# Writing out a two-pass loop so that waits compare with constants, and ordering mask products behind score products

## The chip, the cores and the metric

One core of a Trainium2 chip runs the kernel. The metric is the device time of one execution in microseconds, lower is better. The core has five engines with queues of their own, each of which runs the instruction list written for it: TensorE (PE, with its weight loads as PEld), VectorE (DVE), ScalarE (ACT), GpSimd (POOL) and SyncE (SP, which here only issues transfers). They meet through semaphores: an instruction waits until a semaphore has reached a value, and an instruction that ends adds one to another.

## The reference

Four gated layers on x, float32, shape (4 sequences, 512 tokens, 128). Each layer is a cross-attention with a context of 77 rows and a feed-forward part, both behind a layer norm and added to x with a factor tanh(gate):

```python
x = x + jnp.tanh(g_xattn[i]) * xattn_i(_layernorm(x), ctx_1024, ...)
x = x + jnp.tanh(g_ffn[i]) * ffn_i(_layernorm(x), ...)
```

The kernel numbers the eight parts 0 to 7. Part 0 is a 16-head attention with normed queries and keys, 1 a plain two-layer network, 2 an attention of 8 heads over the 512 tokens and the 77 context rows together, 3 a mixture of 8 experts with the two best kept, 4 a 16-head attention with rotary positions, 5 a small network run three times over x, 6 a 16-head attention with a mask over the 77 keys, 7 a mixture of 8 experts kept up to a summed share of 0.8. Part 6 is the one where the order of products changes:

```python
scores = jnp.einsum('bhqd,bhkd->bhqk', Q, K) * scale
scores = jnp.where(mask == 0, -1e9, scores)
attn = jax.nn.softmax(scores, axis=-1)
```

## The kernel before

The four sequences are worked in two passes ("pairs") of two sequences each. Everything of a pass stays on the chip: x of both sequences, the weights, and the intermediate tiles. The order of the work is written once, by `schedule()`, as a list of steps (`scores`, `less_max`, `hidden`, `expert_out` and some forty more kinds) with their arguments. Each engine's program walks this one list and emits its own share of each step. A step of TensorE fills one of six PSUM slots (S0 and S1 of two banks, T0, T1, G0, G1 of one); another engine reads it out and frees it.

Ahead of the passes stands a prologue: loads, the folding of some weight products on TensorE, constants on VectorE and ScalarE. Then each engine runs its list inside a hardware loop of two turns: `with pe.Fori(0, PAIRS) as pair` (L998), the same for ScalarE (L1212), GpSimd (L1279) and VectorE (L1659), each with `it[0] = pair`, and on SyncE a loop of one turn over `pair_moves` with the last turn written behind it (L640). The list inside is emitted once and the engine jumps back to its start.

Waits go through the class `Signal`. `mark(event)` counts the increments of a semaphore as the list is emitted and remembers at which count each event stands; `at(event)` gives the pair (semaphore, value) to wait for; `value(n)` adds what earlier turns have counted, `it * total + n`. On TensorE `take(i)` (L652) waits until slot i is free and `read(i, event)` (L657) until the reader of an earlier slot is done, so many a step has two waits or three. The program is built twice; the second build knows the counts of the first.

The first step of a pass on VectorE is `norm_stats(0, 0)`, four bn_stats over x of the first sequence (L1306), then their variance (L1310, L1312); GpSimd raises it to the power -1/2 (L1224), VectorE makes the normed tile xn (L1330), TensorE transposes it (L697), ScalarE copies it out, and the query products of part 0 follow (L663 is the helper that issues all products but the transposes). The last step of a pass is `expert_out(7, 1, 7)`, four scalar_tensor_tensor on VectorE (L1427).

In `scores` (L742), for parts 4 and 6, a unit is one tile of 128 tokens by 8 heads. It has two products of 128x308 for two groups of four heads, into the two banks of a slot. In part 6 each is followed by a second product that adds the mask, `ident_r` times `barred` in the type float32r, into the same bank. The other products are float32 and stand in the trace as two records each; the transposes and those in float32r stand as one. A run has 32 units of part 6.

Of the kernel before, what the change touches and what calls it, by code (L numbers as in the profile page):

```python
# [18 lines left out]
PAIRS, NS = 2, 2  # L19
NT = L // 128  # L20
KEYS = 77
# [34 lines left out]
def columns(parts):  # L56
    at, out = 0, {}
    for name, n in parts:
        out[name] = (at, n)
        at += n  # L60
    return out, at

class Signal:
# [9 lines left out]

    def mark(self, *event):
        self.n += 1
        assert event not in self.seen
        self.seen[event] = self.n
        return self.sem, 1

    def at(self, *event):
        return self.value(self.order.get(event, 1) + self.credit)

    def value(self, n):
        it = self.it[0]
        return (self.sem, it * self.known.get("total", 0) + n)

S0, S1, T0, T1, G0, G1 = range(6)
# [1 line left out]
TILES0 = [(s, k) for s in range(NS) for k in (4, 0, 1, 2, 3)]  # L91
# [280 lines left out]
def program(nc, dram, known):  # L372
    steps = schedule()
    it = [0]
    signals = {}
    with ExitStack() as ctx:
        def sb(name, shape, dt=F32):
            return ctx.enter_context(nc.sbuf_tensor(name, shape, dt))
# [8 lines left out]
        for gname, parts in W_GROUPS:  # L387
            cols, total = columns(parts)
# [21 lines left out]
        barred = sb("barred", [128, NT, 4 * KEYS], mybir.dt.float32r)  # L410
        ident_r = sb("ident_r", [128, 128], mybir.dt.float32r)
# [58 lines left out]
        kbd = [arenaD[:, 1280 * s:1280 * s + 16 * KEYS].rearrange("p (h k) -> p h k", h=16) for s in range(NS)]  # L470
# [22 lines left out]
        def slot(i, cols=None, p=128, at=0, p0=0):  # L493
            base = 1024 * i if i < 2 else 2048 + 512 * (i - 2)
            cols = cols if cols is not None else (1024 if i < 2 else 512)
            return psum[p0:p0 + p, base + at:base + at + cols]
# [61 lines left out]
        def tensor_did(*event):  # L558

            for i in range(6):  # L560
                if event in known[f"filled_{i}"]:
                    return filled[i].at(*event)
            return unknown(filled[0], event)

        def reader_did(*event):

            for i in range(6):
                if event in known[f"filled_{i}"]:
                    return free[i].at(*event)  # L570
            return unknown(free[0], event)

# [25 lines left out]
        @block.sync  # L598
        def _(sp):
            def load_x(s, at):  # L600
                sp.dma_start(x[:, s, :, :].rearrange("p t d -> p (t d)"), dram["x"][:, bass.ds(at * (NS * L) + s * L, L)])\
                    .then_inc(loaded_x[s].sem, 16)

            def load_context(at):
                sp.dma_start(ctx_pad[:, :, PAD:PAD + KEYS],
                             dram["ctxT"][:, bass.ds(at * (NS * KEYS), NS * KEYS)].rearrange("p (s k) -> p s k", s=NS))\
                    .then_inc(loaded_ctx.sem, 16)
                sp.dma_start(ctx_rows[:].rearrange("p s d -> p (s d)"),
                             dram["ctx"][:, bass.ds(at * (NS * 128), NS * 128)]).then_inc(loaded_ctx.sem, 16)

            def pair_moves(pair, last):

                it[0] = pair

                sp.wait_ge(*tensor_did("proj", 0, 1, NT - 1))
                sp.dma_start(moe[:], dram["w_moe1"]).then_inc(loaded_moe.sem, 16)

                sp.wait_ge(*reader_did("out", 3, 1, E - 1))
                sp.dma_start(moe[:], dram["w_moe3"]).then_inc(loaded_moe.sem, 16)
                if not last:  # L620

                    sp.wait_ge(*tensor_did("val", 6, 1))
                    load_context(pair + 1)
                for s in range(NS):
                    sp.wait_ge(*reader_did("out", 7, s, E - 1))
                    sp.dma_start(dram["out"][:, bass.ds(pair * (NS * L) + s * L, L)],
                                 x[:, s, :, :].rearrange("p t d -> p (t d)")).then_inc(stored[s].sem, 16)
                    if not last:
                        sp.wait_ge(stored[s].sem, pair * 16 + 16)
                        load_x(s, pair + 1)  # L630

            load_x(0, 0)
            load_context(0)
            sp.dma_start(vec[:], dram["vec"]).then_inc(loaded_small.sem, 16)
            sp.dma_start(rows[:], dram["rows"]).then_inc(loaded_small.sem, 16)
            sp.dma_start(mask[:], dram["mask"]).then_inc(loaded_small.sem, 16)
            for i in range(3):
                sp.dma_start(moe[:, 2048 * i:2048 * i + 2048], dram[f"w_folds{i}"]).then_inc(loaded_folds[i].sem, 16)
            load_x(1, 0)
            with sp.Fori(0, PAIRS - 1) as pair:  # L640
                pair_moves(pair, False)
            pair_moves(PAIRS - 1, True)
            it[0] = 0
            for s in range(NS):
                sp.wait_ge(stored[s].sem, 16 * PAIRS)
# [3 lines left out]
        def _(pe):  # L649
            used = [0] * 6  # L650

            def take(i):  # L652

                used[i] += 1
                pe.wait_ge(*free[i].value(used[i]))

            def read(i, *event):  # L657

                if event not in known[f"filled_{i}"]:
                    pe.wait_ge(*reader_did(*event))  # L660

            def mm(out, lhsT, rhs, start=True, stop=True, shared=False):
                return nc.tensor.matmul(out, lhsT, rhs, start=start, stop=stop, skip_group_check=shared)  # L663
# [78 lines left out]
            def scores(l, s, hf, t, i):  # L742
                if l == 0:
                    read(i, "tq", s, 3, 1)
                else:
                    pe.wait_ge(*(rotated.at(l, s) if l == 4 else reader_did("q", l, s)))
                    pe.wait_ge(*heads_ready.at(l, s))
                take(i)
                if l == 0:

                    for j in range(4):
                        m = 4 * hf + j
                        last = mm(slot(i, 2 * KEYS, at=512 * (j // 2) + 2 * KEYS * (j % 2)),
                                  qT0[s][:, m, t * 128:(t + 1) * 128], kbd0[s][:, m, :, :].rearrange("p r k -> p (r k)"))
                else:
                    for r in range(2):
                        h = 4 * (2 * hf + r)
                        last = mm(slot(i, 4 * KEYS, at=512 * r), rot[s][:, 0, t * 128:(t + 1) * 128],
                                  kbd[s][:, h:h + 4, :].rearrange("p j k -> p (j k)"), stop=l == 4)
                        if l == 6:  # L760
                            last = mm(slot(i, 4 * KEYS, at=512 * r), ident_r[:, :], barred[:, t, :], start=False)
                last.then_inc(*filled[i].mark("sc", l, s, hf, t))

            def turn_probs(l, s, hf, t, k, r, i):
# [230 lines left out]
            pe.wait_ge(consts_ready.sem, 6)  # L995
            pe.wait_ge(loaded_small.sem, 16 * NSMALL)
            fold()
            with pe.Fori(0, PAIRS) as pair:  # L998
                it[0] = pair
                for kind, args in steps:  # L1000
                    if kind in parts:
                        parts[kind](*args)
# [4 lines left out]
        def _(act):  # L1007
# [25 lines left out]
            def head_norm(s, k, i):  # L1033
                p = KEYS if k == 4 else 128
                act.wait_ge(*filled[i].at("q0", s, k))
                if prev_sq[0] is not None:

                    act.wait_ge(*hsum_ready.at(*prev_sq[0]))
                prev_sq[0] = (s, k)
                f(sq[0:p, :], slot(i, 1024, p), ACT.Square).then_inc(*squares.mark(s, k))  # L1040
# [7 lines left out]
            prev_sq = [None]  # L1048
# [160 lines left out]
            act.wait_ge(fold_kept.sem, 8)  # L1209
            for i in (S0, S1, T0, T1, G1):  # L1210
                act.sem_inc(free[i].sem, 1)
            with act.Fori(0, PAIRS) as pair:  # L1212
                it[0] = pair
                for kind, args in steps:
                    if kind in parts:
                        parts[kind](*args)
# [4 lines left out]
        def _(pool):  # L1221
# [54 lines left out]
            pool.memset(ctx_pad[:, :, 0:PAD], 0.0)  # L1276
            pool.memset(ctx_pad[:, :, PAD + KEYS:], 0.0).then_inc(consts_ready.sem, 1)
            pool.wait_ge(consts_ready.sem, 6)
            with pool.Fori(0, PAIRS) as pair:  # L1279
                it[0] = pair  # L1280
                for kind, args in steps:
                    if kind in parts:
                        parts[kind](*args)
# [4 lines left out]
        def _(dve):  # L1288
# [365 lines left out]
            for n, l in enumerate(BIASED):  # L1654
                last = v.tensor_scalar(gbias[:, n, :], W["bias"][:, 128 * n:128 * n + 128], gates_t[:, l:l + 1], None, ALU.mult)
            last.then_inc(spread.sem, 1)
            dve.sem_inc(free[G0].sem, 1)
            dve.wait_ge(spread.sem, 4)
            with dve.Fori(0, PAIRS) as pair:  # L1659
                it[0] = pair  # L1660
                for kind, args in steps:
                    if kind in parts:
                        parts[kind](*args)
# [113 lines left out]
```

## Time and profile before

| what | value |
|---|---|
| median of 3 runs | 1489.48 us (1487.14 to 1491.35) |
| the profiled execution: its time, its span | 1490.01 us, 1488.2 us |
| mean granted TensorE clock over the span | 0.979 |
| TensorE busy, products and weight loads | 1388.7 us (93%), 1133.2 us (76%) |
| VectorE, ScalarE, GpSimd busy | 776.7, 746.8, 142.5 us |
| instructions executed | 26260 |

Busy time counts an engine's own instructions; register, branch and semaphore instructions are not in it, though some views list them, under the engine's name with a q. The first pass runs from about 30 us (28 us on VectorE) to about 754 us, the second from there to the end. Durations of products overlap, since the engine works on several at once: the time from one start to the next is what a product costs in a row of them.

### The profile page before, as it was taken

To read this page: it belongs to the slowest core of one execution; us is meant where nothing else is said; L and a number is where in the kernel's file an instruction comes from. 1 tells how busy PE (TensorE), PEld (TensorE's weight loads), DVE (VectorE), ACT (ScalarE), POOL (GpSimd) and SP (SyncE) were. 2 spreads that over 40 slices of the span, in tenths; PEclk is the share of its full clock that TensorE was granted. 3 is DMA by queue.
4 is the path that set the end of the run, shared out by engine and by line. 5 is a ranking of instruction groups with operands and counts; after the bars stand their busy time and mean duration, and the time that the engine had idled before them with its cause. 6 is when DMAs were issued, how large, how long until landed. Compare 5 with 4: busy or idle time off the path is not lost.

```text
span 1488.2 us, 26260 instructions
## 1 busy us (share of the span) xinstructions
PE 1388.7 (93%) x8852; PEld 1133.2 (76%) x8852; DVE 776.7 (52%) x2083; ACT 746.8 (50%) x1526; POOL 142.5 (10%) x131
## 2 busy tenths in 40 slices
PE   6898999999999988999978899999999998898998
PEld 5686577777998766879947866777789887577898
DVE  4784544554434746643256835445544456475532
ACT  3763455555543454444447635555555435544543
POOL 1054000000000001000011610000000100020000
PEclk9999999999999999989989999999999999999999
DMA  5002000000002000000000020000000020000000
GB/s 206 1 1 114 0 1 1 1 1 2 1 1 81 33 1 1 6 1 12 5 17 1 1 114 1 1 1 1 1 1 1 2 114 2 1 1 1 1 8 8
DMA packets 4038, 27.88 MB, mean 19 GB/s; under 512 B 1054, under 2 KB 1344, under 8 KB 2880
## 3 DMA queue, kind: packets, MB, share of 16 engines
q1 hardware_dynamic: 3184, 22.55, 3.9%
q10 hardware_dynamic: 720, 3.59, 0.6%
q8 instruction: 79, 1.29, 0.4%
q14 instruction: 55, 0.45, 0.1%
HBM read 25.09 MB, written 1.05 MB: 18 GB/s over the span
## 4 chain that ended last, share of the span: by engine, by line
issue 61%; PE 26%; POOL 5%; DVE 4%; ACT 2%; DMA 1%; SPq 0%; DVEq 0%; POOLq 0%; ACTq 0%
PE psum L663 24%; PE psum L697 3%; POOL probs L1270 2%; POOL rs L1224 1%; DMA moe<-in_w_folds_dram 1%; POOL arenaD L1239 1%; POOL probs L1264 1%; DVE arenaA L1597 1%; DVE xn L1330 0%; POOL x L1251 0%; DVE arenaA L1595 0%; ACT seen L1009 0%; DVE stat L1306 0%; ACT arenaB L1009 0%; DVE hn L1348 0%
## 5 line engine op out<-in xcount | busy, mean ns | idle before, releaser
L663 PEld LDWEIGHTS psum<-moe,arenaA 128*128 128x128 f32 x2048 | 239.5, 194 | 8.3 <-issue 1.9
L663 PE MATMUL psum<-moe,arenaA 128*128 128x128 f32 x2048 | 241.9, 278 | 2.2 <-DVE gt L1479 1.4
L1009 ACT ACTIVATE arenaB<-psum 128x512 f32<-128x512 f32 x448 | 167.8, 426 | 109.4 <-PE psum L697 108.0
L1009 ACT ACTIVATE arenaA<-psum,vec 128x512 f32<-128x512 f32 (+1 forms) x208 | 125.4, 614 | 164.3 <-PE psum L663 163.9
L663 PE MATMUL psum<-arenaD,arenaB 128*128 128x128 f32 (+2 forms) x1440 | 188.0, 279 | 8.0 <-ACT arenaB L1009 7.3
L663 PEld LDWEIGHTS psum<-arenaD,arenaB 128*128 128x128 f32 (+1 forms) x1440 | 173.4, 193 | 18.2 <-issue 10.7
L1427 DVE SCALAR_TENSOR_TENSOR x<-psum,gt,x 128x128 f32<-128x128 f32 x256 | 72.1, 344 | 214.0 <-PE psum L663 214.0
L1009 ACT ACTIVATE probs<-probs,nmax 128x589 f32<-128x589 f32 x128 | 100.7, 787 | 164.4 <-DVEq L1453 164.2
L1450 DVE CUSTOM_DVE_ANT_0 probs<-psum,shift 128x589 f32<-128x589 f32 x128 | 98.7, 771 | 149.9 <-PE psum L663 148.6
L697 PE MATMUL psum<-w_first,probs 128*128 128x128 f32 (+2 forms) x1120 | 161.3, 275 | 12.0 <-POOL probs L1270 6.9
L663 PE MATMUL psum<-parts 128*128 128x512 f32 x672 | 166.4, 398 | 0.0
L697 PEld LDWEIGHTS psum<-w_first,probs 128*128 128x128 f32 (+2 forms) x1120 | 130.8, 144 | 35.0 <-issue 24.5
L663 PE MATMUL psum<-seen,qh 128*128 128x512 f32 (+1 forms) x512 | 154.3, 424 | 1.6 <-ACT qh L1009 1.6
L663 PEld LDWEIGHTS psum<-parts 128*128 128x128 f32 x672 | 122.5, 188 | 23.0
L1009 ACT ACTIVATE arenaA<-psum 128x512 f32<-128x512 f32 (+1 forms) x138 | 81.9, 597 | 115.1 <-PE psum L663 108.2
L1224 POOL TENSOR_TENSOR rs<-ve,half_power 128x4 f32<-128x4 f32 x36 | 38.0, 1056 | 1060.4 <-DVE ve L1312 1056.5
L663 PEld LDWEIGHTS psum<-seen,qh 128*128 128x128 f32 x512 | 87.4, 191 | 65.5 <-issue 62.2
L1009 ACT ACTIVATE probs<-probs 128x616 f32<-128x616 f32 x96 | 68.8, 717 | 62.2 <-DVE probs L1374 51.6
L663 PEld LDWEIGHTS psum<-arenaA,arenaB 128*128 128x128 f32 (+1 forms) x640 | 78.1, 192 | 9.7 <-issue 9.2
L663 PE MATMUL psum<-arenaA,arenaB 128*128 128x128 f32 (+1 forms) x640 | 83.7, 278 | 0.0
L1370 DVE TENSOR_REDUCE nmax<-psum 128x8 f32<-128x616 f32 x80 | 63.5, 794 | 35.8 <-PE psum L663 35.3
L1461 DVE TENSOR_SCALAR probs<-probs,rsum 128x589 f32<-128x589 f32 x128 | 67.6, 528 | 6.1 <-DVE rsum L1460 1.8
(203 smaller groups left out, 1797.4 us busy)
## 6 DMA issues: line engine op xcount, KB each, us to landing
moe<-in_w_moe_dram SPq DMA_DIRECT2D x4, 4096.0 KB, 12.9
moe<-in_w_folds_dram SPq DMA_DIRECT2D x3, 1024.0 KB, 10.2
w_l<-in_w_l_dram ACTq DMA_DIRECT2D x1, 1372.0 KB, 12.8
x<-in_x_dram SPq DMA_DIRECT2D x4, 256.0 KB, 3.9
out_dram<-x SPq DMA_DIRECT2D x4, 256.0 KB, 2.1
w_rest<-in_w_rest_dram ACTq DMA_DIRECT2D x1, 768.0 KB, 9.0
w_first<-in_w_first_dram ACTq DMA_DIRECT2D x1, 596.0 KB, 5.4
w_second<-in_w_second_dram ACTq DMA_DIRECT2D x1, 512.0 KB, 6.7
```

Source lines behind the costliest of these rows:

```text
L663: return nc.tensor.matmul(out, lhsT, rhs, start=start, stop=stop, skip_group_check=shared)
L697: return nc.tensor.transpose(out, in_, ident[0:p, 0:p])
L1009: return nc.scalar.activation(out, in_, func, **kw)
L1224: nc.gpsimd.tensor_tensor(rs[:, s, int(again), :], ve[:, s, int(again), :], half_power[:, 0:NT], ALU.pow)\
L1239: nc.gpsimd.tensor_tensor(kbd[s], rot[s][:, 1, 0:KEYS].unsqueeze(1).broadcast_to([128, 16, KEYS]), W["block"].unsqueeze(2).broadcast_to([1 ...
L1264: nc.gpsimd.tensor_tensor(pr, pr, nmax[:, k % 4, :].unsqueeze(2).broadcast_to([128, 8, KEYS]), ALU.add)\
L1270: nc.gpsimd.tensor_tensor(pr, pr, rsum[:, k % 4, 1, :].unsqueeze(2).broadcast_to([128, 8, KEYS]), ALU.mult)\
L1370: v.tensor_reduce(nmax[:, k % 4, :], sc, AX, ALU.max, negate=True).then_inc(*unit_max.mark(l, s, hf, t))
L1427: last = v.scalar_tensor_tensor(x[:, s, t, :], slot(i, 128, at=128 * t), gt[:, s, 7, E * t + e:E * t + e + 1], x[:, s, t, :], ALU.mult, AL ...
L1450: v.tensor_tensor_reduce(row_probs[k % 4], slot(i, 589), shift1[:, s, t, h:h + 1].broadcast_to([128, 589]), 1.0, 3.0e38, ALU.add, ALU.min, ...
L1461: v.tensor_scalar(row_probs[k % 4], row_probs[k % 4], rsum[:, k % 4, 1, 0:1], None, ALU.mult)\
L1597: last = v.tensor_tensor(th, slot(i, 256, at=256 * half), th, ALU.mult)
```

## The change

The loop is written out: each engine's list is emitted twice, with `it[0]` a plain number. `Signal.mark` and `Signal.at` put that number in front of the event, counting goes on through both passes, and `value(n)` is just n. So every wait compares with a constant and no register addition is needed. The lookups in `tensor_did`, `reader_did` and `read` take the number along. SyncE's `pair_moves` is called twice in a plain loop. In `head_norm` of ScalarE the first tile of a pass goes on without the wait on the tile before it, as it did in the loop. Second, in `scores` for part 6 the two score products of a unit come first and the two mask products behind them.

```diff
     def mark(self, *event):
         self.n += 1
+        event = (self.it[0],) + event
         assert event not in self.seen
...
     def at(self, *event):
-        return self.value(self.order.get(event, 1) + self.credit)
+        return self.value(self.order.get((self.it[0],) + event, 1) + self.credit)
 
     def value(self, n):
-        it = self.it[0]
-        return (self.sem, it * self.known.get("total", 0) + n)
+        return self.sem, n
...
-            with sp.Fori(0, PAIRS - 1) as pair:
-                pair_moves(pair, False)
-            pair_moves(PAIRS - 1, True)
+            for pair in range(PAIRS):
+                pair_moves(pair, pair == PAIRS - 1)
...
                         last = mm(slot(i, 4 * KEYS, at=512 * r), rot[s][:, 0, t * 128:(t + 1) * 128],
-                                  kbd[s][:, h:h + 4, :].rearrange("p j k -> p (j k)"), stop=l == 4)
-                        if l == 6:
-                            last = mm(slot(i, 4 * KEYS, at=512 * r), ident_r[:, :], barred[:, t, :], start=False)
+                                  kbd[s][:, h:h + 4, :].rearrange("p j k -> p (j k)"), stop=l == 4, shared=l == 6)
+                    if l == 6:
+                        for r in range(2):
+                            last = mm(slot(i, 4 * KEYS, at=512 * r), ident_r[:, :], barred[:, t, :], start=False, shared=True)
...
-            with pe.Fori(0, PAIRS) as pair:
+            for pair in range(PAIRS):
                 it[0] = pair
...
-                if prev_sq[0] is not None:
+                if prev_sq[0] is not None and (s, k) != TILES0[0]:
...
-            with act.Fori(0, PAIRS) as pair:
+            for pair in range(PAIRS):
...
-            with pool.Fori(0, PAIRS) as pair:
+            for pair in range(PAIRS):
...
-            with dve.Fori(0, PAIRS) as pair:
+            for pair in range(PAIRS):
```

## Rows read from the trace of the kernel before

**Rows 1.** The page, parts 1 and 4: busy time and the chain.

```profile
PE 1388.7 (93%) x8852; PEld 1133.2 (76%) x8852; DVE 776.7 (52%) x2083; ACT 746.8 (50%) x1526; POOL 142.5 (10%) x131
...
issue 61%; PE 26%; POOL 5%; DVE 4%; ACT 2%; DMA 1%; SPq 0%; DVEq 0%; POOLq 0%; ACTq 0%
```

**Rows 2.** Waits of TensorE: in total, times, longest; first and last of 23.

```profile
PE psum L663 <- ACT arenaB L1009: 14.9, 19, 2.3
...
PE psum L697 <- ACT qh L1009: 0.5, 2, 0.2
```

**Rows 3.** Timeline of the seam: start, us, instruction, count [idle before, by whom].

```profile
746.84 7.31 PE L663 MATMUL psum<-moe,arenaA 128*128 128x128 f32 x64
...
754.26 1.13 DVE L1427 SCALAR_TENSOR_TENSOR x<-psum,gt,x 128x128 f32<-128x128 f32 x4 [2.45 <-PE psum L663]
756.12 3.19 PE L663 MATMUL psum<-w_first,ctx_pad 128*77 128x512 f32 x4 [1.97 <-issue]
758.97 0.87 DVE L1306 BATCH_NORM_STATS2 stat<-x 128x6 f32<-128x128 f32 x4 [3.59 <-issue]
...
762.95 1.11 PE L697 MATMUL psum<-w_first,xn 128*128 128x128 f32 x4 [3.64 <-DVE xn L1330]
...
780.63 1.91 PE L663 MATMUL psum<-w_first,ctx_pad 128*77 128x512 f32 x4 [0.80 <-DVE arenaC L1358]
```

**Rows 4.** Loop instructions of L998, L1659, L1279: count, ns least/median/most, first and last start.

```profile
L998 PEldq COMPARE_BRANCH  x2: 83/1842/3600, 752.1 to 1482.4; - x2
...
L1659 DVEq FUSED_REGOPS  x2: 62/62/63, 28.3 to 758.9; - x2
...
L1279 POOLq FUSED_REGOPS  x2: 50/54/58, 9.8 to 653.7; - x2
...
L1279 POOLq COMPARE_BRANCH  x2: 40/42/45, 653.4 to 1383.7; - x2
```

**Rows 5.** Instruction queues of the page: packets, MB, share of 16 engines.

```profile
q8 instruction: 79, 1.29, 0.4%
q14 instruction: 55, 0.45, 0.1%
```

**Rows 6.** Timelines of the first pass's start, on VectorE and TensorE.

```profile
28.44 0.87 DVE L1306 BATCH_NORM_STATS2 stat<-x 128x6 f32<-128x128 f32 x4 [0.23 <-DVE gbias L1655]
...
32.60 0.60 PE L697 MATMUL psum<-w_first,xn 128*128 128x128 f32 x4
...
49.04 1.91 PE L663 MATMUL psum<-w_first,ctx_pad 128*77 128x512 f32 x4 [0.80 <-DVE arenaC L1358]
```

**Rows 7.** Windows at the seam: us, busy (x) by engine, granted clock, DMA.

```profile
756.10:759.00 2.90, 2.88 (x4) 0.65 (x4) 0.03 (x1) 0.00 (x0) 0.00 (x0) 0.60 0.28 96
...
762.90:770.30 7.40, 6.39 (x10) 2.73 (x11) 3.36 (x4) 4.12 (x5) 3.39 (x3) 0.50 0.00 0
```

**Rows 8.** Sequencer instructions of L655 (TensorE) and L1295 (VectorE), columns as rows 4.

```profile
L655 PEldq ALU_OP  x776: 32/32/32, 34.0 to 1478.8; - x194
L655 PEldq EVENT_SEMAPHORE  x568: 51/51/51, 32.5 to 1379.4; - x190
...
L1295 DVEq ALU_OP  x466: 40/40/52, 29.6 to 1413.7; - x156
```

**Rows 9.** Timeline of VectorE in the gates of part 3.

```profile
400.00 0.18 DVE L1509 TENSOR_REDUCE gt<-gt 128x4 f32<-128x32 f32 x1
400.21 0.18 DVE L1510 RECIPROCAL gt<-gt 128x4 f32<-128x4 f32 x1
```

**Rows 10.** Timeline of TensorE, the second half of a unit of part 6.

```profile
588.34 0.68 PE L663 MATMUL psum<-arenaD,qh 128*128 128x308 f32 x2
...
589.00 0.43 PE L663 MATMUL psum<-arenaD,arenaB 128*128 128x72 f32 x2
```

**Rows 11.** Timeline of TensorE, a unit of part 4.

```profile
1242.62 1.20 PE L663 MATMUL psum<-arenaD,kh 128*128 128x308 f32 x4
```

**Rows 12.** Timeline of TensorE, float32r products of part 7.

```profile
744.79 2.21 PE L663 MATMUL psum<-parts 128*128 128x512 f32 x9
```

More of the change, by code:

```diff
@@ L560, in tensor_did @@
             for i in range(6):
-                if event in known[f"filled_{i}"]:
+                if (it[0],) + event in known[f"filled_{i}"]:
                     return filled[i].at(*event)
@@ L568, in reader_did @@
             for i in range(6):
-                if event in known[f"filled_{i}"]:
+                if (it[0],) + event in known[f"filled_{i}"]:
                     return free[i].at(*event)
@@ L657, in read @@
             def read(i, *event):
-                if event not in known[f"filled_{i}"]:
+                if (it[0],) + event not in known[f"filled_{i}"]:
                     pe.wait_ge(*reader_did(*event))
```

## The prediction

> **What bounds the kernel now.** I read the page first, then the waits of the tensor engine, then the seam between the two passes. The page shows TensorE busy for 1388.7 us, 93% of the span; the chain that ended last is 61% "issue", time in which an engine waited for nothing [rows 1]. The reader is to see a kernel that runs at TensorE's own pace. Work taken from another engine is worth something only where TensorE stands still. The list of TensorE's waits has 23 rows, of which the first and the last are shown [rows 2]; together they name 101 waits, most under 1 us. The one large hole outside the start is at the seam, about 754 to 763 us.
>
> **The seam.** VectorE ends the first pass at 754.26 + 1.13 = 755.39 us and starts the second at 758.97, idle for 3.59 us with "issue" as the reason [rows 3]. It waits for no semaphore. TensorE shows the same at 756.12 (1.97 us idle, issue). TensorE's compare-and-branch at the loop's end took 3600 ns, and the first register instruction of VectorE's second pass stands at 758.9; POOL, whose body is short (131 engine instructions in the whole run [rows 1]), had its next at 653.7 after a branch at 653.4 [rows 4]. I read this as long bodies being fetched again from memory after the jump back. The queues of kind "instruction" moved 1.29 + 0.45 MB [rows 5], 66 bytes for each of the 26,260 instructions executed, so the code of each pass was fetched once per pass. Written-out code should need no more of it, and needs no jump.
>
> [...]
>
> **Part 1, the loop's jump.** Behind VectorE's restart stands a strict chain: bn_stats at 758.97, variance, POOL's power, xn, then TensorE's transposes at 762.95, which had waited 3.64 us for xn [rows 3]. So what VectorE gains, TensorE gains. What gap stays? At the start of the first pass the same bn_stats followed the last prologue instruction after 0.23 us [rows 6], with a 62 ns register instruction of the loop's head in it [rows 4], and a move ahead of that; both go, so I take 0.12 us to stay (bounds 0.05 and 0.23). Gain: 3.58 - 0.12 = 3.46 us. TensorE's four products of 756.12 move to about 754.2 and are hidden by VectorE's chain; ScalarE's first work behind the seam hangs on the transposes. What is late next is that chain itself, 762.95 - 758.97 = 3.98 us from bn_stats to TensorE; it stays. SyncE's store and reload of x move along with VectorE's last step, on which they wait, not against it.
>
> **Part 2, the clock at the seam.** TensorE's granted clock is 0.60 from 756.1 to 759 and 0.50 from 762.9 to 770.3, the lower level being 1.2 GHz, after the engine had stood still from 754 to 756 [rows 3, 7]. Its price: from the first transposes to the first product of sequence 1 the second pass takes 780.63 - 762.95 = 17.68 us, the first, at full clock, 49.04 - 32.60 = 16.44 [rows 3, 6]. That is 1.24 us, of which the four transposes (1.11 against 0.60 us) are 0.51. With the change TensorE stands idle from about 755.9 to 759.5 instead of twice for 2 to 4 us. The clock may not fall, or fall and rise sooner. Bounds: 0 and -1.24 us; below 0 because less idling can hardly cost clock. I take -0.3, nearer to no gain, since an idle time near 3.6 us stays.
>
> **Part 3, register arithmetic and waits.** In the loop nearly every wait needs an addition first: at the two most used lines TensorE has 776 ALU_OP of 32 ns, VectorE 466 of 40 ns [rows 8]. They run on the sequencers ahead of queued work. In TensorE's dense runs the pace does not show them: 64 products took 7.31 us with such additions in between, (7.31 - 0.28) / 63 = 0.112 us each, with no gap at a step's edge [rows 3]. So I cost their removal at nothing; the cover is the engine's queue. VectorE's links are alike: 0.03 us from the end of the reduction at 400.00 to the reciprocal at 400.21 [rows 9], each with an addition before it. Without that cover, VectorE's 466 alone are 18.6 us. At most 101 waits at 19 ns, 1.9 us; about a third of TensorE's real waits should be of this kind, so +0.6 us.
>
> **Part 4, the order in layer 6.** A unit has 2 fp32 score products (two records each) and 2 mask products. From 588.34 to the next kind at 589.00 a half takes 0.66 us [rows 10]; two score records are 0.52 us at the pace of four in 1.20 us (1.20 less the 0.42 of the last, over 3, is 0.26) in layer 4 [rows 11], so a mask costs 0.14. Moved behind all scores, the first mask still follows a score and costs that; the second follows a mask, which the trace does not show. Nearest are the `parts` products of the same type with 512 columns: nine in 2.21 us, less 0.40 for the last, over 8, is 0.226 each [rows 12], so 308 columns scale to 0.136. Ends: the 0.112 of a product of 128 columns and the full 0.226. Over 64/2 = 32 units the change is 32 x (0.136 - 0.14) = -0.1 us, between -0.9 and +2.8. I take -0.1. The unit's last product, for which VectorE waits, ends as before.
>
> **Sum.** -3.46 - 0.3 + 0.6 - 0.1 = -3.3 us against the profiled execution's 1490.0 us (span 1488.2 and 1.8 around it): 1486.7. Its time is 0.5 above the median of 1489.48, so the forecast for the median is 1486.2 us. With the bounds (clock 0 to -1.24, waits 0 to +1.9, masks -0.9 to +2.8) it runs from 1483.9 to 1490.7, the outer ends needing all bounds at once; its own likely range is 1484.9 to 1488.0. A measurement of this kernel can tell a difference of about 0.3%, 4.5 us, from none, so the likeliest case counts as the same.
>
> **The rivals.**
> *A, the clock follows.* With the long hole gone the 1.2 GHz stretch goes wholly, and fewer drops come elsewhere. For it: TensorE is dense right up to the seam. Against: 3.6 us idle stay. -3.46 - 1.24 - 0.1 and one stretch at 1.2 GHz fewer in the body, where each 2 us of TensorE's work at that clock cost about 1 us (as the transposes' 1.11 against 0.60 show): -5.8 at 1489.5, 1483.7 us.
> *B, the additions were not free.* Where VectorE and TensorE alternate in short links the sequencer is behind now and then. If a quarter of VectorE's 466 additions and the same number on TensorE's side of such links (32 ns) lay on the path, that is 117 x 0.072 = 8.4 us less beside the seam's 3.3: 1477.8 us. Against: the 0.03 us links and the 0.112 us pace.
> *C, the fetch stays.* The gap is a fetch of the first block of a pass and not a matter of the jump; code at a new address waits as long. Then only the loop's head goes, 0.1 us: 1489.4. For it: the bytes fetched are the same in both forms. Against: no such "issue" hole stands inside a pass, where blocks are fetched too.
> *D, the waits cost more: slower.* EVENT_SEMAPHORE takes the place of the addition on all engines, and 19 ns fall on each hop of the chain. It decides from 3.3 / 0.019, some 175 more hops than I counted; with 300 of them, three times TensorE's 101, it is +5.7 on the forecast less the seam: 1491.9. Against: most waits sit on the product itself.
>
> **How the numbers follow.** Forecast 0.52, A 0.20, B 0.10, C 0.12, D 0.06. Faster by over 0.3% (below 1485.0): most of A (0.15), B, and about a seventh of the forecast (0.07): 0.32. Slower by over 0.3% (above 1494): the far part of D, above all with masks at their upper end, 0.04. Same: 0.64. The range from 1481.5 to 1489.6 leaves out B, D and the far side of A.
>
> **What would show it.** Right: VectorE's bn_stats of the second pass within 0.2 us of the last scalar_tensor_tensor, TensorE's transposes about 3.5 us after that of expert 7; no compare-and-branch; TensorE's ALU_OP gone and its EVENT_SEMAPHORE count up; a mask pair 0.14 us apart. Wrong: an issue gap of over 1 us near the seam on VectorE (C); dense runs under 0.111 us a product, or shorter stretches away from the seam at the same clock (B); the same stretches longer (D).

## The result: 1473.25 us, faster, and below the range

| | before | after |
|---|---|---|
| median of the runs beside each other | 1488.39 us (1487.14 to 1491.35, 4 runs) | 1473.25 us (1472.09 to 1476.52, 4 runs) |
| ratio, 95% interval | | 0.9893, 0.9874 to 0.9911 |
| profiled execution, its span | 1490.0 us, 1488.2 | 1472.09 us, 1470.3 |
| instructions in the span | 26,260 | 23,349 |

Later, beside other kernels, the changed kernel came out at 1476.67 us (ratio 0.9917, 0.9898 to 0.9936) and 1476.28 us (0.9909, 0.9890 to 0.9928). So the gain is 13 to 15 us, about 1% and clear of noise, where 3.3 were forecast.

The page after, parts 1, 3 and 4, answers to [rows 1, 5]; the last line is the chain by engine.

```profile
PE 1368.4 (93%) x8852; PEld 1121.5 (76%) x8852; DVE 776.7 (53%) x2083; ACT 746.5 (51%) x1526; POOL 142.5 (10%) x131
...
q8 instruction: 74, 1.21, 0.3%
q14 instruction: 34, 0.28, 0.1%
...
PE 81%; DVE 11%; ACT 4%; issue 2%; POOL 1%; DMA 0%; SPq 0%; DVEq 0%; ACTq 0%; POOLq 0%
```

The share of "issue" in the chain fell from 61% to 2%, but no time goes with it: e5 below has 61% at 1476.59 us and e6 has 2% at 1481.30 us. The code fetched is less, 1.21 + 0.28 MB for 1.29 + 0.45.

The other engines are as busy as before. TensorE is busy for 20 us less with the same 8852 products: more of the same work ran at full clock. The mean granted clock of the profiled runs was 0.979 before and 0.992 after.

The seam after, by timeline, answers to [rows 3]:

```profile
738.57 7.31 PE L662 MATMUL psum<-moe,arenaA 128*128 128x128 f32 x64
...
745.71 1.88 PE L662 MATMUL psum<-w_first,ctx_pad 128*77 128x512 f32 x4
745.99 1.13 DVE L1427 SCALAR_TENSOR_TENSOR x<-psum,gt,x 128x128 f32<-128x128 f32 x4 [2.45 <-PE psum L662]
747.15 0.87 DVE L1306 BATCH_NORM_STATS2 stat<-x 128x6 f32<-128x128 f32 x4
...
751.03 0.66 PE L696 MATMUL psum<-w_first,xn 128*128 128x128 f32 x4 [3.44 <-DVE xn L1330]
...
767.75 1.91 PE L662 MATMUL psum<-w_first,ctx_pad 128*77 128x512 f32 x4 [0.74 <-DVE arenaC L1358]
```

VectorE goes from its last product's output (745.99 + 1.13 = 747.12) to the next pass at 747.15, a gap of 0.03 us in place of 3.59. From the 64 products to the transposes it is 751.03 - 738.57 = 12.46 us, before 762.95 - 746.84 = 16.11: 3.65 less, where 3.46 were forecast. From the transposes to the products of sequence 1 it is 767.75 - 751.03 = 16.72 us, before 17.68: 0.96 less. The dense run of 64 products is 7.31 us in both.

Windows of TensorE's clock. First two stretches of the kernel before, then wider stretches of the changed one that contain the same work, which lies at 539.0 to 541.9 and 632.9 to 639.4 us there (columns as in [rows 7]; the clock is the third number from the right):

```profile
541.50:545.00 3.50, 3.39 (x11) 2.13 (x11) 1.29 (x6) 1.42 (x3) 1.01 (x1) 0.52 0.00 0
...
637.00:647.50 10.50, 9.43 (x29) 6.00 (x28) 4.01 (x15) 2.14 (x4) 0.00 (x0) 0.51 0.00 0
```

```profile
533.00:546.00 13.00, 10.51 (x47) 6.78 (x46) 6.02 (x21) 7.92 (x21) 1.01 (x1) 1.00 0.00 1
628.00:645.00 17.00, 14.97 (x85) 10.35 (x85) 8.61 (x35) 9.22 (x18) 0.00 (x0) 1.00 0.00 1
```

Before, TensorE's granted clock was 0.50 for 10.2 us from 637.2 us on. After, it was 1.00 throughout. All 16 traces of this case give this clock as a share of full speed and have these two levels alone; products of 128x128 in a row start 112 ns apart at 1.00 and 213 to 214 ns apart at 0.50 (medians, the two kernels). What the prediction and the expectations call 1.2 GHz is the level of 0.50. No trace gives a clock in GHz; as an estimate, the stretches at 0.50 in the trace before are 3.413 us long or whole multiples of it (6.827, 10.24, 13.65), and if 3.413 us are 4096 cycles the level is 1.2 GHz, at which the 213 ns of a product are 256 cycles. I matched product k of one trace with product k of the other, and took the differences of their starts. They move apart by 18.2 us from end to end: 1.3 at the start; 3.8 in the work of parts 4 to 6 of both passes, where the engines wait for each other in short turns, at equal clock; 4.1 in the stretch behind 637 us; 4.5 where four shorter stretches at 0.50, 3.4 us each, went (541, 569, 1265 and 1374 us); 4.5 at the seam and just behind it. The dense experts gave 0.0. A sixth stretch, at 84 us, went too and gave no time. How many such stretches a kernel has differs between its own executions: this one of the changed kernel is its fastest, and e8 and e11, which are the same kernel, still had stretches at 0.50 in some of these places (e8 at 539, 566, 638 and 1263 us).

The list of TensorE's waits hides the gain: added up over all rows it is 94.4 us before and 96.1 after. What shrank stands in the profile as "issue" before a product or not at all.

### The profile page after: what moved, and what is told of

It reads as the page before. It is cut to its first block, busy times and chain, and to the rows that moved or that the text cites. A ratio compares the mean times of both kernels' runs of the same rounds, so it can differ in the third digit from the quotient of the medians.

```text
span 1470.3 us, 23349 instructions
## 1 busy us (share of the span) xinstructions
PE 1368.4 (93%) x8852; PEld 1121.5 (76%) x8852; DVE 776.7 (53%) x2083; ACT 746.5 (51%) x1526; POOL 142.5 (10%) x131
## 3 DMA queue, kind: packets, MB, share of 16 engines
q10 hardware_dynamic: 720, 3.59, 0.6%
q8 instruction: 74, 1.21, 0.3%
## 4 chain that ended last, share of the span: by engine, by line
PE 81%; DVE 11%; ACT 4%; issue 2%; POOL 1%; DMA 0%; SPq 0%; DVEq 0%; ACTq 0%; POOLq 0%
PE psum L662 72%; PE psum L696 9%; DVE xn L1330 1%; DVE nmax L1370 1%; DVE probs L1374 1%; ACT arenaB L1009 1%; ACT arenaA L1009 1%; DVE arenaA L1597 1%; DVE probs L1450 1%; ACT probs L1009 1%; DVE rsum L1379 0%; DVE stat L1306 0%; POOL rs L1224 0%; DVE arenaC L1358 0%; DMA mask<-in_mask_dram 0%
## 5 line engine op out<-in xcount | busy, mean ns | idle before, releaser
L662 PE MATMUL psum<-arenaD,arenaB 128*128 128x128 f32 (+2 forms) x1440 | 185.0, 276 | 7.9 <-ACT arenaB L1009 7.9
## 6 DMA issues: line engine op xcount, KB each, us to landing
moe<-in_w_folds_dram SPq DMA_DIRECT2D x3, 1024.0 KB, 10.5
```

## Experiments

Each kernel is one of the two given, or an earlier one of this list, with the edit shown. Ratios are to the kernel before on the same chip, with 95% intervals; its medians there were 1489.99 us (e1 to e4), 1489.56 (e5 to e8), 1490.54 (e9 to e11) and 1487.52 (e12 to e14). A ratio is not exactly that of two medians: for e12 to e14 the medians give 0.9931, 0.9938 and 0.9938, up to 0.0014 above the ratios.

### The two halves of the change: e1 and e2

e1 is the changed kernel with the old order of masks:

```
-     kbd..., stop=l == 4, shared=l == 6)
- if l == 6:
-     for r in range(2):
-         last = mm(..., ident_r[:, :], barred[:, t, :], start=False, shared=True)
+     kbd..., stop=l == 4)
+     if l == 6:
+         last = mm(..., ident_r[:, :], barred[:, t, :], start=False)
```

> The changed kernel with the masks of part 6 put back behind each score product; everything else written out. Theory M (the new mask order keeps TensorE's clock up at the end of part 6, where before stood at 1.2 GHz for 10.2 us at 637 us and 3.4 us at 1374): the 4.1 + 1.8 us of those two stretches come back, 1479 us. Theory W (all of it is the written-out code): 1473.5 us, within 1 of the changed kernel, and no stretch at 1.2 GHz near 630 to 640 us.

e2 is the kernel before with this edit the other way round, its loop kept.

> The kernel before with nothing but the new mask order. Theory M: 1488.4 - 5.9 = 1482.5 us, with the seam's 3.6 us hole still there. Theory W: 1488 us, within 1 of before.

Measured: e1 1477.75 us, ratio 0.9919 (0.9903 to 0.9936); e2 1489.74 us, 0.9999 (0.9984 to 1.0014). The writing out is the whole effect. e1 alone does not decide this: its time lies near theory M's 1479 us, and its profiled execution still had 3.4 us at a granted clock of 0.50 behind 638 us, where theory W wanted none. What decides are e2, and the changed kernel's own later times, 1476.67 (e8) and 1476.28 us (e11), level with e1. TensorE's timeline of one unit of part 6, e1 first, then the changed kernel:

```profile
584.18 0.76 PE L662 MATMUL psum<-arenaD,qh 128*128 128x308 f32 x2
584.54 0.54 PE L662 MATMUL psum<-barred,ident_r 128*128 128x308 f32 x1
584.92 0.68 PE L662 MATMUL psum<-arenaD,qh 128*128 128x308 f32 x2
585.21 0.54 PE L662 MATMUL psum<-barred,ident_r 128*128 128x308 f32 x1
585.58 0.69 PE L662 MATMUL psum<-arenaD,arenaB 128*128 128x72 f32 x5
```

```profile
583.65 1.27 PE L662 MATMUL psum<-arenaD,qh 128*128 128x308 f32 x4
584.54 0.68 PE L662 MATMUL psum<-barred,ident_r 128*128 128x308 f32 x2
585.06 1.25 PE L662 MATMUL psum<-arenaD,arenaB 128*128 128x72 f32 x10
```

From the first score to the next kind it is 1.40 us in the old order and 1.41 in the new. Over 32 units this is +0.3 us at most (the 0.01 is rounding for the greater part), below what can be measured.

### The seam alone: e3 and e4

e3 has both passes written out, but each engine keeps the number of its pass in a register, and works out by an addition the value to wait for, as in the loop; old masks. In short, against the changed kernel:

```
+ counter = pe.alloc_register(f"turn{turn}")
+ pe.reg_mov(counter, turn)
+ it[0] = pe.snap(counter, ...)          # on four engines
- return self.sem, n
+ return (self.sem, it * self.known.get("total", 0) + n)
```

> Both passes written out, no jump, but every wait still compares with a register and every addition (PE 1250, DVE 1284, ACT 822) is still made; old mask order. Theory A (the additions cost in the short-linked stretches of parts 4 to 6, 3.5 us at equal clock between 478 and 600 us and between 1215 and 1330, and through TensorE's idle time its clock): only the seam's 3.6 + 0.9 us go, 1484 us. Theory J (only the jump cost, the rest of the 15 us being clock stretches that come and go with the phase): as the changed kernel but for the masks, 1473 to 1477 us.

e4 keeps the loop of the kernel before and gives it a hint on four engines; in its trace each of them has a BRANCH_PREFETCH_HINT at the head of each turn, of 31 to 56 ns (the edit is shown for TensorE):

```
- with pe.Fori(0, PAIRS) as pair:
+ with nc.Fori(0, PAIRS, engines=bass.OrderedEngineSet([pe.engine]), hint_back_edge=True) as pair:
```

> The kernel before, loop, register waits and old masks kept, with a prefetch hint for the loop's jump on the four engines. If the seam's hole is the fetch after the jump: compare-and-branch of TensorE under 0.2 us instead of 3.6, VectorE's gap at the seam 0.2 us instead of 3.6, and 1484 us (theory A), the same as with register waits written out. If the gap isn't a fetch: 1488 us.

Measured: e3 1486.45 us, 0.9980 (0.9970 to 0.9990); e4 1485.85 us, 0.9981 (0.9960 to 1.0002). e3 gains the forecast's 3.3 us almost exactly (3.5 by the medians, 1.5 to 4.5 by the interval), with a gap of 0.13 us at VectorE's seam. e4's gain is not shown by its time alone: the interval includes 1, and its 12 runs lie between 1480.39 and 1492.84 us. So whatever the other 9 us are, they come with the constants. In e4's trace the hint did most of what writing out does at the seam, though less than the 0.2 us that were expected of it; its timeline and its sequencer rows (the latter as in [rows 4]):

```profile
751.51 1.13 DVE L1427 SCALAR_TENSOR_TENSOR x<-psum,gt,x 128x128 f32<-128x128 f32 x4 [2.45 <-PE psum L663]
...
753.52 0.87 DVE L1306 BATCH_NORM_STATS2 stat<-x 128x6 f32<-128x128 f32 x4 [0.89 <-DVE x L1427]
```

```profile
L998 PEldq COMPARE_BRANCH  x2: 88/248/408, 749.3 to 1473.5; - x2
```

VectorE's gap is 0.89 us for 3.59, TensorE's branch 408 ns for 3600.

### Which engine: e5

e5 is e3 with TensorE alone waiting on constants; ScalarE, VectorE and GpSimd keep additions and register waits (in short):

```
- turns.append(pe.snap(counter, ...))
+ turns.append(turn)
```

> The pairs are written out as in e3, and ScalarE, VectorE and GpSimd keep their register additions and register waits; only TensorE's waits compare with constants; mask products as before. Theory S (what the constants bring is made at TensorE's real waits, where a late wait sat on a sequencer instruction ahead of the product and now sits on the product's own weight load): the time is that of e1, 1476 to 1480 us. Rival V (it is made on VectorE and ScalarE, whose instructions lose their additions too): it stays where e3 was, 1485 to 1488 us. Half and half: about 1482.

Measured: 1476.59 us, 0.9914 (0.9894 to 0.9933), level with e1 and with the changed kernel beside it. What the constants bring is made on TensorE alone.

### Which wait stands where: e6, e7 and e12

The clue was in one hop of part 4, a hop being the step from one engine's result to the instruction of another that waited for it. VectorE writes xn, TensorE transposes it and goes on with products of arenaB. First the kernel before, then the changed one:

```profile
514.75 0.22 DVE L1386 TENSOR_TENSOR xn<-psum,rsum 128x64 f32<-128x64 f32 x1
515.10 0.14 PEld L697 LDWEIGHTS psum<-w_first,xn 128*128 128x128 f32 x1 [0.36 <-issue]
515.11 0.33 PE L697 MATMUL psum<-w_first,xn 128*128 128x128 f32 x1
...
515.59 1.08 PE L663 MATMUL psum<-arenaD,arenaB 128*128 128x72 f32 x8 [0.15 <-issue]
```

```profile
512.50 0.22 DVE L1386 TENSOR_TENSOR xn<-psum,rsum 128x64 f32<-128x64 f32 x1
512.77 0.14 PEld L696 LDWEIGHTS psum<-w_first,xn 128*128 128x128 f32 x1 [0.29 <-DVE xn L1386]
512.82 0.29 PE L696 MATMUL psum<-w_first,xn 128*128 128x128 f32 x1
...
512.99 1.19 PE L662 MATMUL psum<-arenaD,arenaB 128*128 128x72 f32 x9
```

From VectorE's end to the transposing product: 515.11 - 514.97 = 0.14 us before, 512.82 - 512.72 = 0.10 after; to the first product of arenaB 0.62 against 0.27 us. Both kernels wait here for the same two things: for the operand xn, which comes last, and for a PSUM slot, which came free 0.69 us earlier (before at 514.30 us for 514.99, after at 512.04 for 512.73). In both traces none of the 8852 products carries a wait, 1637 of their weight loads carry one and 7215 none. Of TensorE's semaphore instructions, 769 before and 1283 after, 185 and 347 carry two waits and the others one; of its 1252 additions before, 664 carry one. In this hop of the changed kernel the wait for xn, issued first, is on the product's weight load (at 512.775 us, 42 ns after the semaphore's event), and the wait for the slot is on a semaphore instruction that had run at 512.07. In the kernel before the wait for xn is on the addition that works out the second wait's value, and the wait for the slot is on the weight load. That addition ran at 515.016 us, 29 ns after the event of xn, and everything behind it on the sequencer later still: the weight load at 515.100, then an addition at 515.13, semaphore instructions at 515.22 and 515.48, and the next product's weight load at 515.56. ScalarE's copy of the transposed tile started 0.50 us behind VectorE's end (515.47 - 514.97), with constants 0.42 (513.14 - 512.72).

I then paired each product of a trace with its waits and took those hops in which TensorE had stood idle before the product for 0.05 us or more and the last event came under 0.4 us ahead of the weight load. From that event to the product it is 44 ns where the wait is the product's own, 120 ns where it is an addition's, 135 ns where it is a semaphore instruction's. In the trace before, the last wait was on the product in 57 of 109 such hops, on an addition in 40 and on a semaphore instruction in 12; in the changed one it was on the product in 70 and on a semaphore instruction in 39.

e6 is the changed kernel with the order of TensorE's waits turned round, still constants. e7 is the kernel before with the same edit, loop and additions kept:

```
+ class Behind:                      # stands for pe
+     def wait_ge(self, sem, value): held.append((sem, value))
+ def go():                          # ahead of each product
+     for sem, value in reversed(held):
+         engine.wait_ge(sem, value)
+     held.clear()
```

In e7, and in the kernels built on it, a group with two waits on one semaphore keeps its order.

> The changed kernel, all waits still constants and no addition back; only the order in which TensorE's waits are issued ahead of a product with several is turned round, so that the late one (the operand's) sits on a sequencer instruction of its own and the early one (the buffer's) on the product. Theory S: most of the gain of the constants is lost, 1479 to 1485 us, and the hop from VectorE's end to the product's start is 120 to 140 ns in place of about 44. Rival N (the number of sequencer instructions counts, not which of them waits): stays with the changed kernel, 1472 to 1475 us.

> The kernel before with its loop, its register additions and its mask order; only the order of TensorE's waits ahead of a product with several is turned round, so that the early wait falls on the addition and the late one on the product. The number of instructions is the same. Theory S: the loop keeps its seam (about 3.5 us) but takes most of the rest, 1479 to 1484 us. Rival N: no change, 1488 to 1490 us.

Measured: e6 1481.30 us, 0.9947 (0.9928 to 0.9966), e7 1479.05 us, 0.9933 (0.9910 to 0.9955), with e8 (the changed kernel) at 1476.67 us, 0.9917. Moving one wait per product, with no instruction less, brought 10.5 us to the kernel before and took 4.6 from the changed one. The same hop in e6 and in e7:

```profile
516.04 0.22 DVE L1404 TENSOR_TENSOR xn<-psum,rsum 128x64 f32<-128x64 f32 x1
516.38 0.14 PEld L714 LDWEIGHTS psum<-w_first,xn 128*128 128x128 f32 x1 [0.35 <-issue]
516.41 0.30 PE L714 MATMUL psum<-w_first,xn 128*128 128x128 f32 x1
...
516.64 1.19 PE L679 MATMUL psum<-arenaD,arenaB 128*128 128x72 f32 x9
```

```profile
515.93 0.23 DVE L1405 TENSOR_TENSOR xn<-psum,rsum 128x64 f32<-128x64 f32 x1
516.21 0.14 PEld L716 LDWEIGHTS psum<-w_first,xn 128*128 128x128 f32 x1 [0.29 <-DVE xn L1405]
516.25 0.29 PE L716 MATMUL psum<-w_first,xn 128*128 128x128 f32 x1
...
516.40 1.22 PE L681 MATMUL psum<-arenaD,arenaB 128*128 128x72 f32 x9
```

From VectorE's end to the product of xn and to that of arenaB: e6 0.15 and 0.38 us, e7 0.09 and 0.24. Look at what the profile names: with the late wait on the product the weight load shows "<-DVE xn"; with the late wait on the sequencer it shows "<-issue". In e6 the next group comes after 0.38 us, in the kernel before after 0.62: the held wait costs more there, where an addition and two semaphore instructions follow it, the last at 515.48 us; in e6 two semaphore instructions do, at 516.43 and 516.54.

What was left open was whether the additions cost anything by themselves. e12 is e3 (no jump, all additions) with e7's edit.

> Written out, without the jump; all register additions and register waits are kept, and TensorE's late wait is put on the product (e3 with e7's order). Theory S (only the place of the late wait counts, additions are free): level with e5, 1475 to 1478 us. Rival R (about 3 us belong to the additions that remain on TensorE's sequencer, as the distance of e9 from the changed kernel would have it): 1478 to 1481 us.

Measured: 1477.32 us, 0.9917 (0.9891 to 0.9943), with 26,323 instructions executed. It stands at the ratio of e1, e5 and e8 (0.9919, 0.9914, 0.9917). So the additions cost nothing by themselves that a time can show, as forecast; what they did was to take the late wait off the product.

The traces show this without the clock's coming and going. From 460 to 520 us of the kernel before, which is work of parts 3 and 4, TensorE's granted clock was 1.00 all the time in every trace. By how much the same products take less time than in the kernel before:

| kernels | what TensorE has | us less in this stretch |
|---|---|---|
| e2, e3, e4 | additions, waits in the order of the kernel before | -0.04, -0.01, 0.00 |
| e6 | constants, late wait on the sequencer | 0.54 |
| e7, e9, e12, e13, e14 | additions, late wait on the product | 0.89, 0.84, 0.89, 0.78, 0.86 |
| changed, e1, e5, e8, e10, e11 | constants | 1.01, 1.01, 1.00, 1.01, 1.01, 0.98 |

The jump (e4) and the writing out (e3) give nothing here, the place of the wait gives 0.8 to 0.9, and taking TensorE's additions away as well 0.1 more (e5). Nearly all of what the changed kernel gained in parts 4 to 6 at a granted clock of 1.00 (4.0 of 4.2 us, in four stretches between 460 and 1373 us) fell at or just behind 21 products whose last wait was an addition's before and was their own after.

### Both cures in the loop: e9, e13, e14

e9 is e7 with e4's hint; e13 is e9 and e14 is e7 once more, beside e12.

> The loop and all its register additions stay; the two cures of the runs so far are put together: a prefetch hint for the jump back on four engines (as in e4) and TensorE's late wait on the product (as in e7). Theory S with the seam (the whole gain of the change is these two, and the additions themselves are free): 1475 to 1478 us, level with the changed kernel. Rival (the additions do cost where engines are dense): 1479 to 1482 us, no better than e7.

> e9 a second time, beside e7 and e12. Theory S: 1475 to 1478 us, 3 us below e7 as its seam is. Rival R: 1479 to 1481 us, as in its first run.

> e7 a second time: 1479 us if the hint brings nothing beside the late wait, 1481 to 1483 us if the hint is worth its 3 us here too.

Measured: e9 1479.67 us, 0.9941 (0.9921 to 0.9962), e13 1478.37, 0.9924 (0.9897 to 0.9951), e14 1478.30, 0.9930 (0.9904 to 0.9955). The hint brought nothing that can be measured on top of the late wait, although the seam of e13 is short: VectorE 752.76 + 1.13 to 754.78, 0.89 us, against 3.59 in e14. Product by product e13 gains 2.55 us there on e14. It gives 1.1 back at about 850 us, where it ran 3.4 us longer at a granted clock of 0.50, and it had lost 5.0 before 51 us, where the two traces differ in the clock (17.1 us at 0.50 against 6.8), and 1.7 more at 130 us, with another such stretch of 3.4 us. The windows from 20 to 60 us, e13, then e14:

```profile
20.00:60.00 40.00, 33.73 (x143) 23.11 (x143) 21.39 (x50) 20.20 (x33) 6.69 (x6) 0.79 0.04 14
```

```profile
20.00:60.00 40.00, 33.73 (x175) 23.55 (x175) 24.52 (x53) 23.31 (x39) 6.69 (x6) 0.91 0.04 14
```

In 40 us TensorE ran 143 products there and 175 here. That is one pair of executions, and e9's trace does not show it at the start. One part of the missing gain lies outside the profile: an execution's time is longer than its span by about 1.8 us in the kernel before and in e4, e7 and e14, but by 2.1 to 3.6 us in the runs of e9 and e13, on the mean 0.8 to 1.0 us more than in e7 and e14. What that time is, and where the rest of the short seam's gain went, stays open.

### A better order still: e10, with e11 as control

e10 is the changed kernel; in 63 of its 1203 groups of two or more waits the one that the trace showed as last was issued first, so that it falls on the product.

```
+ held.sort(key=lambda w: (0, w[0].name) if w[1] in LATE.get(w[0].name, ()) else (1, ""))
```

> The changed kernel, its waits still constants; of the 1203 groups of two or more waits ahead of a product, 63 change their order: those in whose trace the wait that ended last sat on a sequencer instruction now have it on the product. About 45 hops would lose some 90 ns each, 4 us if all lie on the path; where the clock follows, more. Theory S: 1470 to 1474 us, below the changed kernel beside it by 2 to 5 us. Rival (those hops are covered): level with it.

> The changed kernel beside the two others on one chip: 1474 to 1477 us.

e8 is the same kernel as e11, with this on record:

> The changed kernel beside the three others on one chip. If the new mask order brings nothing (e2 beside before), it is 1476 to 1479 us, as e1 was; if it brings something once the additions are gone, it stays at 1472 to 1475 us.

Measured: e10 1473.84 us, 0.9904 (0.9882 to 0.9926); e11 1476.28, 0.9909 (0.9890 to 0.9928). The medians differ by 2.4 us in the expected direction, but the intervals overlap nearly whole. In its trace only 6 hops are left with the last wait on a semaphore instruction, for 39 in the changed kernel: 33 x 91 ns (135 less 44) would be 3.0 us. A version that beats the changed kernel is not shown.

## Why the prediction was wrong

**Part 1, the seam: right.** 3.65 us in the trace for 3.46; e3, which has only this, came out 3.5 us below its control (e4 4.1 by the medians, but with 1 inside its interval). Rival C (the fetch stays) fell with the gap of 0.03 us.

**Part 2, the clock at the seam: right in kind, too small.** 0.96 us at the seam for 0.3, inside its bounds, with 3.4 us at a granted clock of 0.50 left of 13.7. The real miss is that I priced the clock only there. Within each kernel the runs' times fall by 0.88 us for each 0.001 of mean granted clock (one slope through all runs of all kernels). By the means over the runs, the kernel before had 0.981, e3 0.9825, e1, e5, e8, e11 and e12 0.987 to 0.989. Reduced to one clock of 0.985 the times are 1486.4 (before), 1484.1 (e3), 1480.5 (e6), 1478.7 to 1479.4 (e1, e5, e8, e11, e12). So of the 12 us between the kernel before and e1, an estimate from this slope puts some 4.5 on the clock and 7.7 elsewhere: 2.3 at the seam and 5.4 at TensorE's hops. That shorter hops raise the mean clock is read from the kernels' means; no run sets the clock apart from them. Rival A named this, with one stretch at the lower clock fewer; in the two profiled executions six went, five of them with a gain.

**Part 3, register arithmetic and waits: the step that failed.** It said that the additions cost nothing because the engine's queue covers them, and that constants would cost 0.6 us more, 19 ns on each hop whose first wait an addition had carried. The first half holds as far as a time can tell: e12 keeps them all and stands level, though the stretch of 60 us above shows about 0.1 us for them. That it is the queue which covers them no run shows. The second has the wrong sign. That additions carry the first wait and that semaphore instructions take their place is what the traces show (664 of the 1252 additions carry one; the semaphore instructions rise from 769 to 1283). But I compared the durations of the two sequencer instructions, 32 and 51 ns [rows 8], and not what stands behind them while they wait. I wrote that such a wait "blocks what is queued behind it on the sequencer", and charged it to the constants; it was the kernel before that had the *late* wait on the sequencer at the costly hops, and there the constants moved the *early* one to it. In 40 of the 109 hops counted in the trace before, the last wait was an addition's; with constants 39 late waits still stand on semaphore instructions, so what counts is which hops were freed and not their number alone. Its price is not 19 ns but 76 (120 less 44) at the product, and up to 0.35 us at the next group (0.62 less 0.27 above). e6 and e7 show the place of the wait as the cause in both directions. (The waits that I called 101 add up to 99 in the list; the bound of 1.9 us is the same.)

**Part 4, the masks: right in the sum, wrong in its sign.** e2 has ratio 0.9999; 1.41 us a unit for 1.40. But the two masks of a unit start 0.37 us apart in all 32 units, where "a mask pair 0.14 us apart" was to be seen. From the last score to the next kind of product the new order takes 0.55 us, 0.29 more than the 0.26 of a score, so a mask adds about 0.14 as forecast; its start in the trace is not a sign of that.

**The rivals.** B had the size (1477.8 us) but not the mechanism: it priced the additions' own 40 and 32 ns on VectorE and TensorE. e5 shows that VectorE's do not matter and e12 that TensorE's own time does not, so its number was luck. Its sign of recognition, "shorter stretches away from the seam at the same clock", is what the trace showed, 3.8 us in parts 4 to 6. D, which forecast slower from the same comparison of 32 with 51 ns, fell with my 0.6.

**The range.** Its bounds for Part 3 were 0 and +1.9: I let constants cost nothing at best. The rows bore no such bound. The list of the 101 waits gave a wait on each hop and not where it was held, and an "issue" of 0.36 us ahead of the weight load at 515.10 was in the trace before.

## What to carry to other kernels

Where a product waits for two things, the one that comes last belongs on the product itself and the one long satisfied on the sequencer ahead of it (44 ns from the event to the product here, for 120 and 135); which is which depends on the order of the waits in the code, and in the kernel before comparing with registers turned it round. "Idle before <-issue" of 0.3 us on a weight load, just behind another engine's result, is how this looks. Where a kernel's TensorE has stretches at the lower clock, the clock can be a part of what shorter hops bring (here an estimated 4.5 us beside 7.7, with the mean granted clock at 0.981 before and 0.987 to 0.989 in e1, e5, e8, e11 and e12), so price both. And a chain that is 61% "issue" says nothing of what can be won: it was 61% in e5 and 2% in e6.

## What the runs showed of the hardware

- From a semaphore's event to the waiting product, with TensorE idle: 44 ns when the wait is its own, 120 on a register addition, 135 on a semaphore instruction ahead of it (medians of 57, 40 and 12 hops of the trace before).
- The jump back over the long bodies of this loop held TensorE's branch for 3600 ns and VectorE for 3.59 us; with the hint 408 ns and 0.89 us. The shorter of TensorE's two branches took 83 ns before and 88 with the hint; by its time (1482.4 and 1473.5 us) it ends the last pass and does not jump back. Without the hint the jump back took over forty times as long (3600 against 83 ns).
- Among the runs of one kernel, 0.001 more of mean granted clock goes with 0.88 us less.
- The start of the same work took 5 us more in an execution that had 10 us more at a granted clock of 0.50 there (17.1 against 6.8, e13 against e14, up to 51 us).
